# Cutting the loop of a five-stage pipeline at another place on each engine, with a new order of steps

## The chip, the cores and the metric

The kernel runs on one core of a Trainium2 chip. The metric is the device time of one execution in microseconds. Five engines matter: PE (matrix multiply), ACT (activation functions and copies), DVE (vector arithmetic), POOL (GpSimd, elementwise here) and SP, which only issues transfers. Each engine works through its own list of instructions in the order written and waits at counters (semaphores) that others raise. The profile is one execution recorded by the hardware profiler.

## The reference

The input x has 128 sequences of 125 time steps by 128 channels. Five layers follow, each on the 117 x 64 features of a sequence; all but the first add their result to their input and normalise it first:

```python
h = L0_tok(x, ...)                     # 9-tap conv to 64 features, / patch norm, sigmoid gate
h = h + L0_attn(layernorm(h), Q, E)    # 8 heads, causal, linear: (sQ s^T masked) (E s)
h = h + L0_ffn(layernorm(h), ...)      # shared MLP + top 2 of 4 experts (3 layers each)
h = h + L1_attn(layernorm(h), ...)     # softmax attention in windows of 64, relative bias
h = h + L1_ffn(layernorm(h), ...)      # top 2 of 16 experts, then layernorm inside
```

The sequences do not touch each other. The output is h, 128 x 117 x 64 in 32-bit floats.

## The kernel before, in words

The 128 sequences are cut into NG = 32 groups of G = 4, so that a feature-major tile is 64 or 128 rows by N = 468 columns, inside one of the eight PSUM banks. h of all groups stays in SBUF (h_all). The five layers are five stages, A to E, of a software pipeline: in turn t, stage A works on group t, B on t-1, C on t-2, D on t-3 and E on t-4. There are 36 turns.

Each stage is cut into steps, and a step has a part on each engine it needs. `C.mlp_out`, for instance, is 16 matmuls on PE (L621) and one copy to SBUF with bias on ACT (L798). The table ORDER (L76) lists for each engine, by hand or by a planner outside the file, in which order it goes through its parts within a turn. `run` (L378) walks this list: turns 0 to 4 and 32 to 35, in which not all stages are active, are written out; turns 5 to 31 are one hardware loop (`Fori`) on each engine. `Counts` (L121) gives the counter values to wait for, as constants or as registers computed from the loop variable. SP has its own small loop (L414): load of group t, then store of group t-4.

Steps that matter below, in the order in which they feed each other at the end of a turn and the start of the next:

- A.conv (L459), A.conv_fold, A.conv_out (L990): the convolution; DVE writes h. A.center (DVE L934, ACT L726), A.variance (DVE L945, POOL L1157), A.normalise (DVE L948, writing at L952): the normalisation of stage B's input. A.center reduces (L929) and subtracts (L931) on DVE; ACT squares (L735); DVE reduces (L946); POOL adds epsilon and raises to -1/2 (L1160, L1162: `rstd`); DVE multiplies (L952 or L958).
- C.h2.1 (PE L603, ACT L840, DVE L1081, which writes `hid`), C.h2_shared (ACT L844), C.mlp_out (PE L621, ACT L798), C.r_out (PE L554, DVE L1011, which adds stage C's result to h).
- E.normalise2 (DVE L1125 to L1136): final scaling of stage E's result into `y_out`, which SP stores.
- B.to_features (PE L444, transposes of `normed`; ACT L750, `keys`), B.state, B.query.0 to .3 (PE L496, ACT L780 `queries`), B.omega (PE L518), B.zed. B.to_features waits for A.normalise and, since it writes PSUM bank 0, for C.r_out of the turn before.
- D.center (same instructions as A.center, on stage D's input, which C.r_out completes), D.to_features (PE L444 into bank 2, ACT L750 `feats`), D.window_q and .window_k (PE L579, L580). For stages C, D, E a split into a high part (ACT L742) and a low part (POOL L1168, `parts`) lies between normalise and to_features.
- E.expert_in.j, E.expert_out.j (PE L579/L690/L694, ACT L889/L898, DVE L1108, POOL L1201), eight pairs of experts.

Of the kernel before, what the change touches and what calls it, by code (L numbers as in the profile page):

```python
# [25 lines left out]
B, LX, CIN, TAPS, F = 128, 125, 128, 9, 64  # L26
L = LX - TAPS + 1
G = 4
NG = B // G
# [17 lines left out]
STAGES = 5  # L47
# [13 lines left out]
def offsets(widths):  # L61
    at, out = 0, {}
    for name, n in widths.items():
# [11 lines left out]

ORDER = {  # L76
    "pe": (
        "B.to_features.0 B.state.0 B.query.0 B.query.1 B.query.2 D.to_features.0 B.query.3 D.window_q.0 "
        "D.window_k.0 B.omega.0 E.to_features.0 D.window_v.0 E.gate.0 B.zed.0 E.expert_in.0 D.score.0 B.omega.1 "
        "E.expert_in.1 D.flip.0 D.score.1 B.zed.1 E.weights.0 D.mix.0 E.expert_out.0 B.r.0 E.expert_in.2 D.flip.1 "  # L80
        "E.expert_out.1 D.score.2 E.expert_in.3 E.expert_out.2 D.mix.1 B.r_out.0 E.expert_in.4 E.expert_out.3 "
        "D.flip.2 D.score.3 C.to_features.0 E.expert_in.5 D.mix.2 C.gate.0 C.h1_shared.0 E.expert_out.4 "
        "E.expert_in.6 D.flip.3 C.h1.0 E.expert_out.5 E.expert_in.7 C.h1.1 D.mix.3 E.expert_out.6 C.h1.2 C.h1.3 "
        "D.project.0 E.expert_out.7 D.r_out.0 C.weights.0 A.conv_load.0 E.residual.0 C.h2.0 A.conv.0 C.h2.1 "
        "A.conv_out.0 C.h2_shared.0 C.mlp_out.0 C.r_out.0 "
    ),
    "act": (
        "D.center.0 B.to_features.0 B.state.0 E.center.0 B.query.0 D.normalise.0 B.query.1 B.query.2 "
        "D.to_features.0 B.query.3 E.normalise.0 D.window_q.0 D.window_k.0 E.to_features.0 C.center.0 D.window_v.0 "
        "B.zed.0 E.expert_in.0 E.top.0 D.score.0 E.expert_in.1 D.flip.0 E.weights.0 B.zed.1 D.score.1 "  # L90
        "C.normalise.0 E.expert_out.0 E.expert_in.2 E.expert_out.1 D.flip.1 B.r.0 E.expert_in.3 E.expert_out.2 "
        "D.score.2 E.expert_in.4 E.expert_out.3 D.flip.2 C.to_features.0 E.expert_in.5 D.score.3 C.h1_shared.0 "
        "C.soft.0 E.expert_out.4 E.expert_in.6 C.h1.0 D.flip.3 E.expert_out.5 E.expert_in.7 C.top.0 C.h1.1 "
        "E.expert_out.6 C.h1.2 C.h1.3 D.project.0 E.expert_out.7 C.weights.0 A.conv_load.0 C.h2.0 A.conv_fold.0 "
        "E.center2.0 C.h2.1 C.h2_shared.0 A.center.0 C.mlp_out.0 "
    ),
    "dve": (
        "D.center.0 D.variance.0 E.center.0 D.normalise.0 E.variance.0 E.normalise.0 B.omega.0 C.center.0 E.gate.0 "
        "E.top.0 D.score.0 C.variance.0 B.omega.1 E.weights.0 D.score.1 C.normalise.0 D.mix.0 E.expert_out.0 "
        "E.expert_out.1 D.score.2 E.expert_out.2 D.mix.1 B.r_out.0 E.expert_out.3 D.score.3 D.mix.2 C.gate.0 "  # L100
        "C.soft.0 E.expert_out.4 C.top.0 E.expert_out.5 D.mix.3 E.expert_out.6 C.weights.0 E.expert_out.7 "
        "D.r_out.0 A.conv_load.0 A.conv.0 E.residual.0 E.center2.0 C.h2.0 A.conv_fold.0 E.variance2.0 A.conv_out.0 "
        "A.center.0 C.h2.1 A.variance.0 E.normalise2.0 A.normalise.0 C.r_out.0 "
    ),
    "pool": (
        "D.variance.0 D.normalise.0 E.variance.0 E.normalise.0 D.window_k.0 E.weights.0 E.expert_out.0 "
        "C.variance.0 E.expert_out.1 E.expert_out.2 C.normalise.0 E.expert_out.3 E.expert_out.4 E.expert_out.5 "
        "E.expert_out.6 C.weights.0 E.expert_out.7 A.conv.0 E.variance2.0 A.variance.0 "
    ),
}  # L110


def schedule(name, active):

    for word in ORDER[name].split():
        s, step, k = word.split(".")
        if "ABCDE".index(s) in active:
            yield step, "ABCDE".index(s), int(k)


class Counts:  # L121

    def __init__(self, eng, it):
        self.eng, self.it, self.known = eng, it, {}

    def __call__(self, s, per=1, more=None):

        more = per if more is None else more  # L130
        if isinstance(self.it, int):
            return per * (self.it - s) + more
        key = (per, more - per * s)
        if key not in self.known:
            self.known[key] = self.eng.snap(self.it * per + (more - per * s))
        return self.known[key]

    def before(self, s, per=1):
# [11 lines left out]
def tower(nc, x, split_w, plain_w, exact_w, out):  # L150
    with ExitStack() as ctx:  # L151
# [111 lines left out]
        moe = sb("moe", [128, N])  # L263
        y_res = normed[E_ + 1]
        y_out = sb("y_out", [128, GF])


        bank = [ctx.enter_context(nc.psum_tensor(f"bank{i}", [128, 512], F32)) for i in range(8)]
# [108 lines left out]

        def run(eng, name, steps):  # L378

            def iteration(it, active):  # L380
                n = Counts(eng, it)
                for step, s, k in schedule(name, active):
                    if step in steps:
                        steps[step](n, it, s, k)

            for t in range(STAGES):
                iteration(t, range(0, t + 1))
            with eng.Fori(STAGES, NG) as it:
                iteration(it, range(STAGES))
            for t in range(NG, NG + STAGES - 1):  # L390
                iteration(t, range(t - NG + 1, STAGES))

        block = ctx.enter_context(nc.Block())

# [2 lines left out]
        def _(sp):  # L397
# [13 lines left out]
                             per_seq(y_out[tok, :])).then_inc(out_stored, 16)  # L411


            for t in range(STAGES):  # L414
                load(Counts(sp, t), t, A_, 0)
            store(Counts(sp, STAGES - 1), STAGES - 1, E_, 0)
            with sp.Fori(STAGES, NG) as it:
                n = Counts(sp, it)
                load(n, it, A_, 0)
                store(n, it, E_, 0)  # L420
            for t in range(NG, NG + STAGES - 1):
                store(Counts(sp, t), t, E_, 0)
            sp.wait_ge(out_stored, 16 * NG)


# [486 lines left out]
        def _(dve):  # L912
# [21 lines left out]
            def center(n, it, s, k):  # L934
                y = norm_of(s)
                if s == A_:
                    settle()
                else:
                    dve.wait_ge(h_ready[y - 1], n(s))
                    v.nop()  # L940
                center_of(n, y, per_seq(hg(it, s)))

            def variance(n, it, s, k):
# [181 lines left out]
            def normalise2(n, it, s, k):  # L1125
                y = E_ + 1
                dve.wait_ge(ln_rstd[y], n(E_))
                v.tensor_tensor(per_seq(normed[y][tok, :]), per_seq(centered[y][tok, :]), over_f(rstd[y][tok, :]), ALU.mult)  # L1128
                settle()
                v.tensor_tensor(per_seq(normed[y][tok, :]), per_seq(normed[y][tok, :]), over_b(pl("gamma", rows=tok), F), ALU.mult)  # L1130
                settle()
                v.tensor_tensor(per_seq(normed[y][tok, :]), per_seq(normed[y][tok, :]), over_b(pl("beta", rows=tok), F), ALU.add)  # L1132
                settle()
                dve.wait_ge(out_stored, n(E_, 16, 0))
                v.nop()
                v.tensor_tensor(y_out[tok, :], normed[y][tok, :], hg(it, E_), ALU.add).then_inc(out_made, 1)  # L1136

            run(dve, "dve", {"center": center, "variance": variance, "normalise": normalise, "conv_load": conv_load,
# [164 lines left out]
```

## Time and profile before

| | |
|---|---|
| median of 3 runs | 2522.77 us (2521.85 to 2529.84) |
| profiled execution | 2525.77 us, span 2524.0 us |
| PE busy | 2238.1 us, 89% of the span |
| DVE, ACT, POOL busy | 1404.9, 1313.3, 727.4 us (56%, 52%, 29%) |
| mean granted PE clock | 0.876 of 2.4 GHz |
| moved by DMA | 17.04 MB, mean 7 GB/s |

A busy PE is not one at its peak, as matmuls overlap in the records. "PE" rows are matmuls and transposes, "PEld" rows the loading of their weights. The number in front of a timeline row is its start in us from the beginning of the span, the second its duration (of several merged instructions, of the whole). A bracket at the end gives the idle time just before and what ended it.

### The profile page before, as it was taken

The page shows a single profiled execution, that of the slowest core. Times are in us where ns is not written, and L with a number is a line of the kernel's source. Part 1 is how long each engine was busy: PE and PEld are TensorE (multiplying, and loading weights), DVE is VectorE, ACT ScalarE, POOL GpSimd, SP SyncE. Part 2 cuts the span into 40 slices and gives each one's busy share as a digit, 9 for nine tenths or more (in the row PEclk, how much of TensorE's full clock was granted, in tenths as well). Part 3 has the DMA queues.
Part 4 walks back from the last instruction along what each step waited for, and adds up shares of the span by engine and source line. Part 5 has one row for each costly group of instructions (what it writes and reads, how often), then busy time and mean ns, then how long its engine had stood idle before and what let it go on. Part 6 is the DMA issues. An engine that isn't in the chain of part 4 may idle for free. (4 is left out here: it accounts for less than half of the span.)

```text
span 2524.0 us, 40011 instructions
## 1 busy us (share of the span) xinstructions
PE 2238.1 (89%) x12960; PEld 1259.6 (50%) x12960; DVE 1404.9 (56%) x3684; ACT 1313.3 (52%) x2692; POOL 727.4 (29%) x880
## 2 busy tenths in 40 slices
PE   4689999999999999999999999999999999999774
PEld 2345455455555455555545555555555554555442
DVE  2245555665556565555566565556655555656553
ACT  2235555555555555555555554555555555555442
POOL 1012333232223322232332333332332232233222
PEclk7678988998888998889899898889988888999787
DMA  2000000000000000000000000000000000000000
GB/s 81 5 5 5 7 7 6 6 0 6 6 6 6 6 6 0 6 6 6 6 6 1 5 6 6 6 6 6 0 6 6 6 6 6 3 3 3 3 3 4
DMA packets 32021, 17.04 MB, mean 7 GB/s; under 512 B 15600, under 2 KB 31600, under 8 KB 31728
## 3 DMA queue, kind: packets, MB, share of 16 engines
q1 hardware_dynamic: 31984, 16.58, 2.3%
q8 instruction: 19, 0.31, 0.1%
q14 instruction: 18, 0.15, 0.0%
HBM read 12.75 MB, written 3.83 MB: 7 GB/s over the span
## 5 line engine op out<-in xcount | busy, mean ns | idle before, releaser
L1201 POOL TENSOR_TENSOR moe<-moe,pair_out 128x468 f32<-128x468 f32 x192 | 227.4, 1184 | 412.0 <-DVE pair_out L1108 412.0
L889 ACT ACTIVATE hid_e<-bank,plain 128x468 f32<-128x468 f32 x512 | 305.6, 649 | 69.5 <-PE bank L580 66.9
L579 PE MATMUL bank<-feats,split_hi 128*128 128x468 f32 x736 | 329.1, 447 | 6.9 <-ACT hid L834 4.6
L1108 DVE TENSOR_TENSOR pair_out<-pair_out,bank 128x468 f32<-128x468 f32 x256 | 164.2, 642 | 253.5 <-ACT pair_out L898 253.5
L580 PE MATMUL bank<-feats,split_lo 128*128 128x468 f32 x736 | 293.0, 398 | 0.0
L694 PE MATMUL bank<-hid_e,plain 128*64 128x468 f32 x1024 | 259.1, 585 | 0.0
L898 ACT ACTIVATE pair_out<-bank,plain 128x468 f32<-128x468 f32 x256 | 166.0, 649 | 136.6 <-PE bank L694 136.0
L579 PEld LDWEIGHTS bank<-feats,split_hi 128*128 128x128 f32 x736 | 147.7, 201 | 178.5 <-issue 157.6
L1003 DVE TENSOR_TENSOR omega<-bank,plain 128x512 f32<-128x512 f32 x128 | 82.2, 684 | 239.8 <-PE bank L518 239.8
L496 PE MATMUL bank<-keys,plain 64*128 64x468 f32 x256 | 182.7, 898 | 30.9 <-ACT keys L750 24.5
L1162 POOL TENSOR_TENSOR rstd<-var_eps,minus_half 117x4 f32<-117x4 f32 x160 | 173.8, 1086 | 22.7
L518 PE MATMUL bank<-queries,keys 64*64 64x256 f32 (+1 forms) x1024 | 158.2, 533 | 3.6 <-ACT zed L790 2.3
L580 PEld LDWEIGHTS bank<-feats,split_lo 128*128 128x128 f32 x736 | 150.2, 204 | 11.9
L1185 POOL TENSOR_TENSOR k_head<-k_win,plain 128x512 f32<-128x512 f32 x128 | 129.8, 1046 | 42.0 <-ACT k_win L850 42.0
L735 ACT ACTIVATE normed<-centered 117x256 f32<-117x256 f32 x160 | 66.2, 414 | 145.0 <-DVE centered L931 145.0
L1160 POOL TENSOR_TENSOR var_eps<-var,eps_tile 117x4 f32<-117x4 f32 x160 | 35.3, 221 | 366.4 <-DVE var L946 366.4
L1095 DVE RECIPROCAL inv_sum<-bank 128x128 f32<-128x128 f32 x128 | 122.2, 955 | 26.8 <-PE bank L662 26.8
L644 PE MATMUL bank<-k_head,q_bd 128*128 128x512 f32 x256 | 136.5, 615 | 0.2 <-POOL k_head L1185 0.2
L1178 POOL TENSOR_TENSOR w_parts<-weight,w_parts 117x64 fp32r<-117x64 f32 (+1 forms) x64 | 17.4, 272 | 410.9 <-ACT w_parts L820 410.9
L690 PE MATMUL bank<-w_feats,exact 128*128 128x468 f32 x256 | 110.2, 430 | 25.9 <-DVE pair_out L1108 23.3
L750 ACT ACTIVATE feats<-bank 128x468 fp32r<-128x468 f32 x96 | 53.9, 562 | 142.2 <-PE bank L444 142.1
L1087 DVE TENSOR_REDUCE neg_max<-bank 128x8 f32<-128x512 f32 x128 | 88.3, 690 | 55.9 <-PE bank L645 55.9
(171 smaller groups left out, 4442.3 us busy)
## 6 DMA issues: line engine op xcount, KB each, us to landing
x_in<-x_dram SPq DMA_DIRECT2D x32, 250.0 KB
out_dram<-y_out SPq DMA_DIRECT2D x32, 117.0 KB
h_all<-split_dram SPq DMA_DIRECT2D x1, 1792.0 KB, 7.3
plain<-plain_dram SPq DMA_DIRECT2D x1, 1696.0 KB, 10.9
h_all<-exact_dram SPq DMA_DIRECT2D x1, 960.0 KB, 12.7
```

What stands on the lines that cost most here:

```text
L496: mm(bank[p % 2][:, 0:N], pl("q0", p * 128, 128, rows=rows), feats[B_][rows, 0:N], start=True, stop=True).then_inc(q_psum, 1)
L518: last = mm(bank[par][HB * c:HB * c + m, pair_half(b)], feats[B_][rows, b * L + c * HB:b * L + c * HB + m], asked(rows, b, c), start=True, ...
L579: mm(to, hi(name, at, 128), v, start=True, stop=False)
L580: return mm(to, lo(name, at, 128), v, start=False, stop=True)
L644: mm(bank[2][:, :], q_bd[:, b * 128:(b + 1) * 128], k_head[:, b * 512:(b + 1) * 512], start=True, stop=False)
L694: last = mm(bank[7][64 * i:64 * i + 64, 0:N], pl("w2e", e * F, F), hid_e[e % 4][:, :], start=True, stop=True)
L889: fn(hid_e[e % 4][:, :], bank[4 + e % 2][:, 0:N], ACT.Relu, bias=pl("b1e", e, 1)).then_inc(e_relu[e % 4], 1)
L898: fn(pair_out[j % 4][:, :], bank[7][:, 0:N], ACT.Identity, bias=pl("b2e", j, 1)).then_inc(e_taken[j % 2], 1)
L1108: v.tensor_tensor(pair_out[j % 4][:, :], pair_out[j % 4][:, :], bank[6][:, 0:N], ALU.mult)\
L1162: g.tensor_tensor(rstd[y][tok, :], var_eps[y][tok, :], minus_half[tok, :], ALU.pow).then_inc(ln_rstd[y], 1)
L1185: last = g.tensor_tensor(k_head[:, b * 512:(b + 1) * 512].rearrange("f (h k) -> f h k", h=NH1), k_win[:, b * WS:(b + 1) * WS].unsqueeze(1) ...
L1201: g.tensor_tensor(moe[:, :], moe[:, :], pair_out[j % 4][:, :], ALU.add).then_inc(e_added[j % 2], 1)
```

## The change

Each entry of ORDER may carry how many turns ahead (+) or behind (-) its group is counted. `run` passes the shifted turn number to the step, and a written-out turn leaves out steps whose group does not exist. The unrolled turns go from FIRST = -2 to 5 and from 30 to 36, with a loop of 24 turns between, from 6 to 29. Since the engines meet only at counters, a label that all entries of a list share moves nothing but the cut: PE's list now starts with D.project and its end of turn (labelled -1), ACT's with D.window_q, DVE's with E.normalise2, POOL's with E.expert_out.1. Steps of different labels at a list's ends can pass each other across the turn's border. SP goes through the same `run`, with A.load two turns ahead of E.store.

The order inside the lists is new as well. The wait in `center` is now carried by a one-element memset on DVE instead of a nop, and the nop ahead of the write of `y_out` is gone. No computation is added or left out. The diff, without most of the table:

```diff
 ORDER = {
     "pe": (
-        "B.to_features.0 B.state.0 B.query.0 B.query.1 B.query.2 D.to_features.0 B.query.3 D.window_q.0 "
...
+        "D.project.0-1 D.r_out.0-1 C.weights.0-1 A.conv_load.0-1 E.residual.0-1 C.h2.0-1 A.conv.0-1 C.h2.1-1 "
...
+    "sp": (
+        "A.load.0+2 E.store.0 "
     ),
...
-def schedule(name, active):
+def schedule(name):
 
     for word in ORDER[name].split():
         s, step, k = word.split(".")
-        if "ABCDE".index(s) in active:
-            yield step, "ABCDE".index(s), int(k)
+        ahead = int(k[1:] or 0)
+        yield step, "ABCDE".index(s), int(k[0]), ahead
+
+
+TURNS = [s - ahead for name in ORDER for _, s, _, ahead in schedule(name)]
+FIRST, LAST = min(TURNS), max(TURNS)
+STEADY = LAST + 1
...
-            def iteration(it, active):
-                n = Counts(eng, it)
-                for step, s, k in schedule(name, active):
+            def iteration(it):
+                counts = {}
+                for step, s, k, ahead in schedule(name):
+                    if isinstance(it, int) and not 0 <= it + ahead - s < NG:
+                        continue
                     if step in steps:
-                        steps[step](n, it, s, k)
-
-            for t in range(STAGES):
-                iteration(t, range(0, t + 1))
-            with eng.Fori(STAGES, NG) as it:
-                iteration(it, range(STAGES))
-            for t in range(NG, NG + STAGES - 1):
-                iteration(t, range(t - NG + 1, STAGES))
+                        n = counts.setdefault(ahead, Counts(eng, it, ahead))
+                        steps[step](n, it + ahead if ahead else it, s, k)
+
+            for t in range(FIRST, STEADY):
+                iteration(t)
+            with eng.Fori(STEADY, NG + FIRST) as it:
+                iteration(it)
+            for t in range(NG + FIRST, NG + LAST):
+                iteration(t)
...
-                    v.nop()
+                    v.memset(pause[:, :], 0.0)
...
-                v.nop()
```

Three places of the new order follow, as the built programs have them. A number behind a name is its buffer: for `normed`, `centered`, `var`, `rstd`, `total`, `parts` and `feats`, 1 is stage B's input, 2, 3, 4 those of C, D, E, and 5 the second normalisation in E. REGISTER_ALU and COMPARE_AND_BRANCH close the loop; the rows behind them are the first of the next turn. Line numbers of after are 9 higher (8 from L1136 on).

ACT at the end of a turn, before: A.center's square stands ahead of C.mlp_out's copy to `hid1`.

```order
L844 ACTIVATE hid2<-bank0,plain 128x468
L735 ACTIVATE normed1<-centered1 117x256
L798 ACTIVATE hid1<-bank1,plain 128x234
L388 REGISTER_ALU
L388 COMPARE_AND_BRANCH
L735 ACTIVATE normed3<-centered3 117x256
L750 ACTIVATE keys<-bank0 128x468
L775 ACTIVATE state<-bank1 64x4x64 x2
L735 ACTIVATE normed4<-centered4 117x256
L780 ACTIVATE queries<-bank0 128x4x117
L742 ACTIVATE parts3<-normed3 117x4x64
L780 ACTIVATE queries<-bank1 128x4x117
```

ACT there, after: the copy first, then the squares of stages B and D, and `keys`.

```order
L853 ACTIVATE hid2<-bank0,plain 128x468
L807 ACTIVATE hid1<-bank1,plain 128x234
L744 ACTIVATE normed1<-centered1 117x256
L744 ACTIVATE normed3<-centered3 117x256
L759 ACTIVATE keys<-bank0 128x468
L784 ACTIVATE state<-bank1 64x4x64 x2
L751 ACTIVATE parts3<-normed3 117x4x64
L744 ACTIVATE normed2<-centered2 117x256
L744 ACTIVATE normed4<-centered4 117x256
L788 REGISTER_ALU
L789 ACTIVATE queries<-bank0 128x4x117
```

The square of `normed1` moved behind the copy, and C.center and E.center (`normed2`, `normed4`) moved ahead of the first `queries`.

DVE at the end of a turn, before: A.center, C.h2.1 (`hid2`), A.variance, E.normalise2, A.normalise, C.r_out (`h_all` from bank 0).

```order
L929 TENSOR_REDUCE total1<-h_all 117x4
L931 SCALAR_TENSOR_TENSOR centered1<-total1,h_all 117x256
L1081 TENSOR_TENSOR hid2<-hid2,bank1 128x468
L946 TENSOR_REDUCE var1<-normed1 117x4
L1128 TENSOR_TENSOR normed5<-centered5,rstd5 117x256
L1130 TENSOR_TENSOR normed5<-normed5,plain 117x256
L1132 TENSOR_TENSOR normed5<-normed5,plain 117x256
L1134 ISA
L1136 TENSOR_TENSOR y_out<-normed5,h_all 117x256
L952 TENSOR_TENSOR normed1<-centered1,rstd1 117x512
L1011 TENSOR_TENSOR h_all<-bank0,h_all 117x2x2x64
```

DVE there, after (left out at the dots: the loop's end and the first three instructions of E.normalise2).

```order
L1090 TENSOR_TENSOR hid2<-hid2,bank1 128x468
L938 TENSOR_REDUCE total1<-h_all 117x4
L940 SCALAR_TENSOR_TENSOR centered1<-total1,h_all 117x256
...
L1144 TENSOR_TENSOR y_out<-normed5,h_all 117x256
L955 TENSOR_REDUCE var1<-normed1 117x4
L1020 TENSOR_TENSOR h_all<-bank0,h_all 117x2x2x64
L949 MEMSET pause 1x1
L938 TENSOR_REDUCE total3<-h_all 117x4
L940 SCALAR_TENSOR_TENSOR centered3<-total3,h_all 117x256
L961 TENSOR_TENSOR normed1<-centered1,rstd1 117x512
```

C.h2.1 moved ahead of A.center, E.normalise2 ahead of A.variance, and A.normalise (`normed1`) behind C.r_out and D.center (`total3`, `centered3`).

PE at the start of stage B's work, before: B.to_features, B.state, B.query.0 to .2, D.to_features (`parts3`), B.query.3, D.window_q and .window_k.

```order
L444 MATMUL bank0<-plain,normed1 128x117 x4
L485 MATMUL bank1<-normed1 64x64 x8
L496 MATMUL bank0<-keys,plain 128x468
L496 MATMUL bank1<-keys,plain 128x468
L495 ISA
L496 MATMUL bank0<-keys,plain 128x468
L444 MATMUL bank2<-plain,parts3 128x117 x4
L495 REGISTER_ALU
L496 MATMUL bank1<-keys,plain 128x468
L579 MATMUL bank3<-feats3,split_hi 128x468
L580 MATMUL bank3<-feats3,split_lo 128x468
```

PE there, after.

```order
L453 MATMUL bank0<-plain,normed1 128x117 x4
L494 MATMUL bank1<-normed1 64x64 x8
L505 MATMUL bank0<-keys,plain 128x468
L505 MATMUL bank1<-keys,plain 128x468
L453 MATMUL bank2<-plain,parts3 128x117 x4
L588 MATMUL bank3<-feats3,split_hi 128x468
L589 MATMUL bank3<-feats3,split_lo 128x468
L588 MATMUL bank2<-feats3,split_hi 128x468
L589 MATMUL bank2<-feats3,split_lo 128x468
L504 REGISTER_ALU
L505 MATMUL bank0<-keys,plain 128x468
L504 REGISTER_ALU
```

D.to_features and the window products moved ahead of B.query.2 and .3; E.to_features and D.window_v (not in the first piece, where they follow B.omega.0) stand ahead of B.omega.0.

## Rows read from the trace of the kernel before

**Rows 1.** Page, section 1: busy us (share of the span) xinstructions of each engine.

```profile
PE 2238.1 (89%) x12960; PEld 1259.6 (50%) x12960; DVE 1404.9 (56%) x3684; ACT 1313.3 (52%) x2692; POOL 727.4 (29%) x880
```

**Rows 2.** Windows, one turn each (stretch, us, busy us (instructions) by engine, clock, DMA).

```profile
1151.02:1223.13 72.11, 66.42 (x405) 37.29 (x406) 43.75 (x115) 40.68 (x85) 22.59 (x28) 0.93 0.02 5
1223.13:1298.29 75.16, 69.46 (x406) 39.64 (x406) 43.74 (x115) 40.79 (x85) 22.61 (x28) 0.89 0.02 5
```

**Rows 3.** Windows inside the two turns: around and in the stretch of low clock.

```profile
1169.20:1179.50 10.30, 10.00 (x31) 4.45 (x31) 1.49 (x4) 4.63 (x11) 5.03 (x8) 0.52 0.01 3
...
1232.00:1241.20 9.20, 5.67 (x44) 2.87 (x42) 6.98 (x17) 3.57 (x9) 3.41 (x5) 1.00 0.14 37
1241.20:1258.30 17.10, 16.80 (x65) 9.95 (x68) 5.49 (x17) 6.80 (x17) 6.81 (x9) 0.51 0.01 2
...
1237.60:1241.40 3.80, 2.93 (x24) 1.53 (x24) 2.04 (x6) 2.24 (x6) 1.47 (x2) 1.00 0.35 92
```

**Rows 4.** Waits: engine line waited for: total us, times, longest.

```profile
PE bank L621 <- DVE hid L1081: 48.4, 30, 1.6
...
PE bank L573 <- POOL w_parts L1178: 28.9, 33, 2.1
...
PE bank L690 <- DVE pair_out L1108: 23.3, 37, 1.4
```

**Rows 5.** Lines of PE, each shape apart (busy, mean ns | idle before, releasers).

```profile
L496 PE MATMUL bank<-keys,plain 64*128 64x468 f32 x256 | 182.7, 898 | 30.9 <-ACT keys L750 24.5 <-ACT queries L780 6.5
...
L444 PE MATMUL bank<-plain,normed 117*128 117x117 f32 x128 | 20.6, 285 | 25.8 <-DVE h_all L1011 15.5 <-DVE normed L952 10.3
```

**Rows 6.** Timeline of DVE at a turn's end (start, us, line, operands [idle <-releaser]).

```profile
1232.75 0.42 DVE L929 TENSOR_REDUCE total<-h_all 117x4 f32 x1
...
1233.59 0.64 DVE L1081 TENSOR_TENSOR hid<-hid,bank 128x468 f32<-128x468 f32 x1
1234.15 0.42 DVE L946 TENSOR_REDUCE var<-normed 117x4 f32<-117x256 f32 x1
...
1236.07 0.43 DVE L1136 TENSOR_TENSOR y_out<-normed,h_all 117x256 f32<-117x256 f32 x1 [0.17 <-issue]
1236.41 0.68 DVE L952 TENSOR_TENSOR normed<-centered,rstd 117x512 f32<-117x512 f32 x1
1237.15 0.42 DVE L1011 TENSOR_TENSOR h_all<-bank,h_all 117x256 f32 x1
1237.75 0.42 DVE L929 TENSOR_REDUCE total<-h_all 117x4 f32 x1 [0.17 <-DVE h_all L1011]
```

**Rows 7.** Timeline of ACT, same place.

```profile
1232.69 0.65 ACT L844 ACTIVATE hid<-bank,plain 128x468 f32<-128x468 f32 x1 [1.14 <-PE bank L610]
1233.70 0.42 ACT L735 ACTIVATE normed<-centered 117x256 f32<-117x256 f32 x1 [0.36 <-DVE centered L931]
1236.12 0.46 ACT L798 ACTIVATE hid<-bank,plain 128x234 f32<-128x234 f32 x1 [2.01 <-PE bank L621]
...
1239.10 0.54 ACT L750 ACTIVATE keys<-bank 128x468 f32<-128x468 f32 x1
...
1244.63 0.56 ACT L750 ACTIVATE feats<-bank 128x468 fp32r<-128x468 f32 x1 [0.41 <-PE bank L444]
```

**Rows 8.** Timeline of PE, same place.

```profile
1237.63 0.62 PE L444 MATMUL bank<-plain,normed 117*128 117x117 f32 x4 [0.52 <-DVE h_all L1011]
...
1239.69 1.70 PE L496 MATMUL bank<-keys,plain 64*128 64x468 f32 x4 [0.83 <-ACT keys L750]
...
1243.55 1.04 PE L444 MATMUL bank<-plain,parts 117*128 117x117 f32 x4
...
1248.24 2.28 PE L518 MATMUL bank<-queries,keys 64*128 64x256 f32 x10
```

**Rows 9.** Timeline of POOL, same place.

```profile
1235.11 1.16 POOL L1162 TENSOR_TENSOR rstd<-var_eps,minus_half 117x4 f32<-117x4 f32 x1
...
1242.32 0.73 POOL L1168 TENSOR_TENSOR parts<-normed,parts 117x256 fp32r<-117x256 f32 x1 [0.99 <-ACT parts L742]
```

## What was predicted

> **What bounds the kernel now.** I read the page's engine shares first: PE is busy 89% of the span, no other engine above 56% [rows 1]. So the order of the other engines matters only where it makes PE wait. Next the run cut into turns of the pipeline, from one A.conv_load to the next; the reader should see two kinds [rows 2]. In each four turns of the middle, two last 75.1 to 75.2 us, one 74.5 and one 72.1, mean 74.2 us. The difference is the granted clock of TensorE, 0.89 against 0.93. Cut finer, the clock is 1.00 at a turn's end, falls to its lower level (0.50, 1.2 GHz) soon after the end and comes back 17.1 us later in a long turn, 10.3 us later in a short one [rows 3]. That prices a microsecond of low clock: (75.16 - 72.11)/(17.1 - 10.3) = 0.45 us of turn. Ahead of each fall stands the one thin place of PE: from 1232.0 to 1241.2 it is busy 5.67 of 9.20 us [rows 3].
>
> What makes it thin is in the waits of PE [rows 4, 5], per turn: 48.4/30 = 1.6 us for DVE's `hid` before C.mlp_out, 28.9/33 = 0.9 us for POOL's `w_parts`, 23.3/37 = 0.6 us for DVE's `pair_out`, 30.9/32 = 1.0 us for `keys` and `queries`, 25.8/32 = 0.8 us before B.to_features. The three timelines of one turn's end show why [rows 6 to 8]. It is a chain: DVE `hid` L1081, PE C.mlp_out, ACT L798, PE C.r_out, DVE L1011, PE B.to_features, ACT `keys`, PE B.query. Beside it runs the normalisation of stage B's input, which before is off the path: its square on ACT at 1233.70 is done 2 us before L798.
>
> **The change part by part.** No matmul, activation or transfer is added or removed. The labels +1, +2, +3, -1 mostly only say where an engine's loop body is cut, since each engine runs its own list and meets the others at semaphores. What counts is the row of steps that results.
>
> (a) *C.h2.1 ahead of A.center on DVE.* L1081 starts at 1232.75 where L929 stood, not at 1233.59: 0.84 us earlier [rows 6]. ACT's L844, which C.mlp_out also needs, ends at 1233.34 [rows 7], as L1081 now does. PE's C.mlp_out, ACT's L798 and C.r_out all come 0.84 us earlier: L798 at 1235.28 to 1235.74, and C.r_out, which before fills the 0.57 us between the end of L798 and L1011, ends at about 1236.3.
>
> (b) *A.center behind C.mlp_out on ACT, and E.normalise2 ahead of A.variance on DVE.* The square L735 of stage B's input now waits behind L798, so it ends at 1236.15 instead of 1234.12. On DVE, A.center (0.84 us, as in (a)), the loop cut (0.17) and E.normalise2 (1.93 us, from the end of L946, 1234.15 + 0.42, to that of L1136, 1236.50) fill 1233.39 to 1236.3, then A.variance runs. From L946's start to the end of `rstd` on POOL are 2.12 us (1234.15 to 1236.27) [rows 6, 9], so `rstd` is there at 1238.4. D.center, now ahead of A.normalise, fits in that gap and costs nothing more (its cover is POOL's 2.12 us). L952 takes 0.68 us: 1239.1. B.to_features starts at 1239.17 instead of 1237.63. The wait removed in (a) is turned into a larger one: PE stands 2.9 us there instead of 0.5 [rows 8]. Bounds: if ACT reached A.center in time, -0.84 us; if DVE is also late by its loop cut and its store wait, +2.2. I take +1.54.
>
> (c) *The first wait for `keys` goes.* Before, ACT is held at D.center's square until 1239.10 and copies `keys` late [rows 7]; now D.center is ahead of B.to_features by more. B.to_features to `keys` to B.query.0 is 0.62 + 0.6 us, so query.0 starts at 1240.4 instead of 1239.7. Of the +1.54, +0.7 is left. Queries 0 and 1 take 1.7 us [rows 8] and end at 1242.1.
>
> (d) *D.to_features and D.window_q directly behind B.query.1, B.query.2 and .3 after them.* D.center's step starts 0.6 us after L1011's start, and the low parts are done at 1243.05, 5.3 us later [rows 6, 9]. Now C.r_out runs at 1236.7, which gives 1242.6, plus up to 0.68 for A.normalise in front: 1242.9. PE waits 0.8 us, where before it came at 1243.55 with the data ready. D.window_q then needs ACT's copy: 1243.55 to 1245.19 is 1.64 us, of which the transposes cover 1.0 [rows 7, 8]; 0.6 us of wait, before covered by B.query.3. Both together: bounds 0 and +2.2, taken +1.4, less the 0.15 us by which the second wait for `queries` shrinks. At the end of B.query.3 and window_k, the point that is 1248.24 before, PE is then 0.7 + 1.4 - 0.15 = 1.95 us late.
>
> (e) *Third part of the turn.* C.top no longer stands ahead of E.expert_out.5 on DVE: the 0.6 us for `pair_out` mostly go. C.weights on ACT is behind D.project, which now follows E.expert_out.7 on PE; 0.9 us of waiting become about 0.6 + 0.1. E.top's exponential stands behind D.score.0 on ACT, and B.omega.1 waits 0.25 us for `zed`. Sum -0.5 (bounds -1.3 and +0.8).
>
> (f) *Loop cut, pauses, SP.* DVE's cut costs at most 0.17 us (L1011 ends at 1237.57, D.center starts at 1237.75) [rows 6], PE's is hidden in the 0.52 us wait. Now PE's lies between E.expert_out.7 and D.project: 0 to 0.5 us, taken 0.1 with (e). Three small memsets replace nops, in DVE's idle time. SP issues the load of two turns ahead before the store, so a store waits for the next turn's conv_load. A load and a store issued together are over in about 5 us (DMA share 0.35 until 1241.4, then 0.01) [rows 3]; the store is needed some 11 us after that point. Cost 0.
>
> (g) *The low clock.* PE arrives 1.95 us late inside the low stretch. If the clock returns at the same time as before, 1.95 us of work moves to full clock, which gives 0.98 back; if it returns after the same work, nothing comes back. I take the middle, -0.5.
>
> Sum per turn: +1.95 - 0.5 - 0.5 = +0.95 us. All but the first of 32 groups' turns have this seam: 31 x 0.95 = +29 us. The profiled execution took 2525.77 us, so 2555; it lies 3.0 us over the median 2522.77, so 2552 us. Bounds per turn -1.3 and +3.0, or -40 and +93 us.
>
> **The rivals.** *The low stretch gets shorter (faster).* That some turns have 10.3 us of it with the same list shows that small shifts decide. If every turn became a short one, 74.2 falls to 72.1, -2.1; with +1.45 of waits and nothing else, -0.65 x 31 = -20: 2503; with (b) at its lower half, 2485. For it: query.2, query.3, window_q and window_k now run unbroken. Against: two new gaps right before them.
>
> *The low stretch gets longer (much slower).* With 2.9 us of standstill the clock can fall at B.to_features rather than at query.1, 3 to 4 us earlier: 3.5 x 0.45 = +1.6 us a turn, 0.95 + 1.6 = 2.55, x 31 = +79: 2602. For it: the gap. The Trainium skill ("TensorE: Matmul & The Clock Gate", "HAM oscillation — how this bites in real kernels") says that a wait repeated in every tile throttles the clock in every tile; by that rule, the trace agrees, since each turn has its fall. The same page's "Part 4: PE-mode transpose" has it that transposes do not count as work for the clock as other matmuls do; no row here shows that alone, and D.to_features between two waits would be such a place.
>
> *The waits cancel (no change).* If (b) is +0.7 and (d) +0.7 because my 2.12 us hide slack, the sum is within 0.2 us a turn: 2520 to 2530.
>
> *The seam hides, the rest counts (faster).* If DVE and ACT are ahead at the seam, (b) is -0.84 and (e) -0.9: -1.2 x 31 = -37: 2486. For it: (a) is real. Against: ACT cannot pass L798.
>
> *The store blocks DVE (slower).* If load plus store took over 11 us, L1136 would stop DVE at the seam; 5 us over would be 5 x 27 = +135: 2658. Against: rows 3.
>
> **How the numbers follow.** Forecast (2535 to 2578) 0.43; longer low stretch 0.14; store 0.01; no change 0.12; shorter low stretch 0.20; seam hidden 0.10. A measurement tells 0.3% (7.6 us) from nothing. Slower 0.58, same 0.12, faster 0.30. The range is 2490 to 2605; the forecast's own is 2535 to 2578.
>
> **What would show it.** Timeline at a turn's end: C.mlp_out about 0.8 us after C.h2_shared, then a wait of 2.5 to 3 us at B.to_features ended by DVE `normed` (A.normalise), with ACT's square behind the result copy. In PE's waits, `normed` by DVE should total 80 to 95 us, `hid` by DVE fall from 48 to about 25, and D.to_features wait for POOL `parts` some 25 us. Turns of 75 to 76 us. I am wrong if B.to_features still waits about 0.5 us, or if the turn changes by the clock column alone.

## The result and the profile after

The change made the kernel faster: 2484.32 us (median of 4 runs, 2484.15 to 2485.12) against 2523.62 us of before beside it (4 runs); ratio 0.9841, 95% interval 0.9823 to 0.9858. The forecast was 2552 us, slower, with a range of 2490 to 2605; the measured time lies below that range. The profiled execution took 2484.38 us, its span is 2482.6 us against 2524.0. PE's busy time fell from 2238.1 to 2149.9 us with the same 12960 matmuls, and its mean granted clock rose from 0.876 to 0.901. That pair is the first thing to see: the same work took less time on the engine, so it ran faster, and the waits around it need not have become shorter.

Waits of PE after (columns as in [rows 4]):

```profile
PE bank L453 <- DVE normed L961: 91.9, 32, 5.2
PE bank L588 <- ACT hid L843: 29.2, 31, 2.6
PE bank L630 <- ACT hid L853: 26.6, 32, 0.8
PE bank L453 <- POOL parts L1176: 23.4, 3, 11.6
PE bank L563 <- ACT probs_t L807: 22.2, 32, 0.7
PE bank L588 <- ACT feats L759: 20.8, 32, 0.7
...
PE bank L699 <- DVE pair_out L1117: 4.2, 7, 1.4
...
PE bank L582 <- POOL w_parts L1186: 3.3, 2, 2.1
```

The wait for A.normalise, 0.3 us a turn before [rows 5: 10.3 us in 32], is 91.9/32 = 2.9 us. `hid` before C.mlp_out fell from 1.6 to 0.8 us and is now ended by ACT [rows 4]. `feats` before D.window_q costs 0.65 us, `probs_t` before D.r_out 0.7, `pair_out` and `w_parts` are all but gone. One wait nobody forecast: C.h1.3 waits 0.9 us for ACT's `hid` L843. D.to_features waits only in the first turns, while the pipeline fills (23.4 us in 3, before 23.0 in 3).

The turns, one A.conv_load to the next, three in a row that repeat through the loop (columns as in [rows 2]):

```profile
1208.84:1281.41 72.57, 65.36 (x406) 37.46 (x406) 43.48 (x118) 40.85 (x85) 22.50 (x28) 0.93 0.02 5
1281.41:1353.88 72.47, 65.20 (x406) 37.26 (x406) 43.48 (x118) 40.58 (x85) 22.42 (x28) 0.93 0.02 5
1353.88:1427.28 73.40, 66.36 (x406) 38.40 (x406) 43.45 (x118) 40.71 (x85) 22.42 (x28) 0.91 0.02 5
```

A mean of 72.8 us stands against 74.2 before, with clock 0.91 to 0.93 against 0.89 and 0.93 [rows 2]. Inside the first of them:

```profile
1215.90:1225.10 9.20, 5.00 (x31) 2.90 (x32) 7.17 (x19) 2.48 (x5) 1.41 (x3) 1.00 0.00 0
1225.10:1235.30 10.20, 9.55 (x38) 5.22 (x38) 2.46 (x7) 6.46 (x15) 5.90 (x7) 0.50 0.00 0
1235.30:1281.40 46.10, 43.74 (x307) 24.82 (x306) 29.06 (x79) 28.55 (x58) 12.51 (x15) 1.00 0.00 0
```

Here is the answer to [rows 3]. The thin place ahead of the fall has become thinner (5.00 us of PE work in 9.20, before 5.67), but the low clock lasts 10.2 us where it lasted 17.1 in most turns of before (13.7 us in every third turn, the one with clock 0.91). The seam follows, to be laid beside [rows 6 to 8]. DVE: C.h2.1, A.variance, C.r_out, A.normalise.

```profile
1218.00 0.63 DVE L1090 TENSOR_TENSOR hid<-hid,bank 128x468 f32<-128x468 f32 x1
...
1221.80 0.41 DVE L955 TENSOR_REDUCE var<-normed 117x4 f32<-117x256 f32 x1
1222.13 0.42 DVE L1020 TENSOR_TENSOR h_all<-bank,h_all 117x256 f32 x1
...
1223.68 0.69 DVE L961 TENSOR_TENSOR normed<-centered,rstd 117x512 f32<-117x512 f32 x1 [0.18 <-POOL rstd L1170]
```

ACT: C.h2_shared, C.mlp_out, the square of A.center, `keys`.

```profile
1218.12 0.65 ACT L853 ACTIVATE hid<-bank,plain 128x468 f32<-128x468 f32 x1 [1.14 <-PE bank L619]
1220.75 0.46 ACT L807 ACTIVATE hid<-bank,plain 128x234 f32<-128x234 f32 x1 [1.98 <-PE bank L630]
1221.11 0.41 ACT L744 ACTIVATE normed<-centered 117x256 f32<-117x256 f32 x1
...
1225.15 0.56 ACT L759 ACTIVATE keys<-bank 128x468 f32<-128x468 f32 x1 [1.19 <-PE bank L453]
```

PE: C.r_out, B.to_features, B.query.0 and .1, D.to_features, B.query.2 and .3.

```profile
1221.26 0.48 PE L563 MATMUL bank<-plain,hid 128*117 128x128 f32 x2 [0.55 <-ACT hid L807]
1224.52 0.59 PE L453 MATMUL bank<-plain,normed 117*128 117x117 f32 x4 [2.78 <-DVE normed L961]
...
1226.08 2.86 PE L505 MATMUL bank<-keys,plain 64*128 64x468 f32 x4
1228.87 1.04 PE L453 MATMUL bank<-plain,parts 117*128 117x117 f32 x4
...
1232.42 1.93 PE L505 MATMUL bank<-keys,plain 64*128 64x468 f32 x4
```

ACT's square stands at 1221.11 behind the copy L807, DVE's variance at 1221.80, and B.to_features starts 2.8 us after C.r_out. The four matmuls of B.query.0 and .1 took 1.70 us before the fall [rows 8]; here they run at 1.2 GHz and take 2.86 us: the fall has moved ahead of the queries.

### The profile page after: what moved, and what is told of

Same layout as the page of the kernel before. It is cut to its first block and busy times, and to the rows that moved or that the text cites. A ratio compares the mean times of both kernels' runs of the same rounds, so it can differ in the third digit from the quotient of the medians.

```text
span 2482.6 us, 39864 instructions
## 1 busy us (share of the span) xinstructions
PE 2149.9 (87%) x12960; PEld 1227.8 (49%) x12960; DVE 1397.2 (56%) x3780; ACT 1312.5 (53%) x2692; POOL 723.4 (29%) x880
## 5 line engine op out<-in xcount | busy, mean ns | idle before, releaser
L588 PE MATMUL bank<-feats,split_hi 128*128 128x468 f32 x736 | 336.8, 458 | 51.0 <-ACT hid L843 29.2
L505 PE MATMUL bank<-keys,plain 64*128 64x468 f32 x256 | 153.6, 1055 | 0.0
L798 ACT ACTIVATE zed<-bank 128x512 f32<-128x512 f32 x64 | 38.5, 602 | 195.1 <-PE bank L546 195.1
L527 PE MATMUL bank<-queries,keys 64*64 64x256 f32 (+1 forms) x1024 | 116.6, 412 | 10.9 <-ACT queries L789 4.9
L1176 POOL TENSOR_TENSOR parts<-normed,parts 117x256 fp32r<-117x256 f32 x96 | 71.0, 739 | 140.6 <-ACT parts L751 140.6
```

Of the source, the lines that this page charges most:

```text
L505: mm(bank[p % 2][:, 0:N], pl("q0", p * 128, 128, rows=rows), feats[B_][rows, 0:N], start=True, stop=True).then_inc(q_psum, 1)
L588: mm(to, hi(name, at, 128), v, start=True, stop=False)
```

## The experiments

Two numbers are read from every run: the time, and the microseconds of low clock in the whole execution, as 2 x (1 - mean clock) x span, since the trace shows two levels of the clock, 1 and 0.5. For before that is 2 x 0.124 x 2524.0 = 626 us, for after 492 us.

Four words are used below. The *frame* is the new way of cutting the loops, with the memsets for nops; the *seam* is the end of a turn up to B.to_features; the *head* is the steps from B.to_features to E.gate; a *filler* is a matmul whose result nobody reads, put where PE waits.

| kernel | median us | ratio to before (95%) | mean clock | low clock, us |
|---|---|---|---|---|
| after | 2484.3 | 0.984 (0.982 to 0.986) | 0.901 | 492 |
| cut_only | 2465.7 | 0.980 (0.974 to 0.987) | 0.901 | 487 |
| seam_old | 2458.0 | 0.977 (0.973 to 0.982) | 0.931 | 338 |
| head_old | 2548.1 | 1.013 (1.008 to 1.018) | 0.877 | 624 |
| before_gap | 2558.4 | 1.017 (1.012 to 1.022) | 0.867 | 680 |
| memset_only | 2538.7 | 1.002 (1.001 to 1.004) | 0.872 | 650 |
| cut_sp_old | 2468.1 | 0.976 (0.974 to 0.979) | 0.907 | 456 |
| head_only | 2457.5 | 0.970 (0.968 to 0.973) | 0.924 | 374 |
| cut_dve | 2503.4 | 0.993 (0.991 to 0.995) | 0.889 | 555 |
| cut_rest | 2526.6 | 1.003 (1.001 to 1.005) | 0.886 | 570 |
| filled | 2431.5 | 0.961 (0.959 to 0.962) | 0.969 | 151 |
| before_filled | 2365.9 | 0.939 (0.936 to 0.941) | 0.963 | 174 |
| filled_best | 2379.0 | 0.943 (0.940 to 0.945) | 0.946 | 257 |
| after_filled | 2414.0 | 0.954 (0.952 to 0.957) | 0.967 | 159 |
| cut_filled | 2363.0 | 0.935 (0.932 to 0.938) | 0.960 | 189 |

Before itself moved between 2500.5 and 2534.9 us over these runs, so kernels are compared through their ratios to the executions of before that ran beside them, 1% being 25 us. The clock columns are of the one profiled execution, which was not always a typical one: cut_sp_old shows 0.907 where its other three executions had 0.894 to 0.900, and cut_rest 0.886 where its other nine had 0.873 to 0.880.

**The cut, the seam, the head.** Two theories stood against each other on why the clock came back sooner: the long standstill itself, or the order of the steps behind it.

*cut_only*: the lists of before, rotated so that each engine's loop is cut about where after cuts it. The table of before, for example on PE, became

```diff
-"B.to_features.0 B.state.0 ... C.h1.3 D.project.0 E.expert_out.7 ... C.r_out.0"
+"D.project.0-1 E.expert_out.7-1 ... C.r_out.0-1 B.to_features.0 ... C.h1.3.0"
```

> The order of before in the new frame: loop cut at the same steps as after, SP's load two turns ahead, memsets for nops. Theory gap (the 2.9 us standstill ahead of B.to_features moves the fall of the clock ahead of the queries, and the stretch of low clock that follows is short for that) and theory order (the new order of steps behind B.query.1 brings the clock back sooner, the standstill only costs): both expect the time of before, 2515 to 2530 us, with 15.4 us of low clock a turn. Theory cut (the other cut of the loop or SP's order brings the gain): about 2484 us.

Measured: 2465.7 us. Both theories fell, and theory cut, which named the cause, was 18 us too high. Without one step in another order, the new frame alone gave 2.0%, no less than the whole change (the intervals overlap).

*seam_old*: after with the old end of turn.

```diff
 act: C.h2_shared
-C.mlp_out A.center
+A.center C.mlp_out
 dve:
-C.h2.1 A.center | E.normalise2 A.variance C.r_out D.center A.normalise
+A.center C.h2.1 | A.variance E.normalise2 A.normalise C.r_out D.center
```

> After, with the end of the turn as before: A.center's square ahead of C.mlp_out on ACT; A.center, C.h2.1, A.variance, E.normalise2, A.normalise, C.r_out, D.center on DVE. The wait for A.normalise falls from 2.9 to about 0.5 us a turn. Theory order: the low clock stays 10 to 14 us a turn and the waits saved come on top, 1.5 x 31 = 46 us, so 2430 to 2455 us. Theory gap: the fall comes at query.1 again and lasts 15 to 17 us, 2510 to 2540 us.

Measured: 2458.0 us, low clock down by a third. Theory gap had 2510 to 2540 us, theory order 2430 to 2455; without the standstill the clock gains more, not less. But by the ratios the saving is 0.67% or 17 us, not 46, because another wait appears in PE's waits:

```profile
PE bank L455 <- POOL parts L1178: 80.4, 33, 11.6
PE bank L632 <- DVE hid L1092: 47.9, 30, 1.6
```

D.to_features, now that B.query.0 and .1 run at full clock, waits (80.4 - 23)/30 = 1.9 us for its low parts. Low clock is cheap here: the turns of this kernel differ little in time, whatever their clock.

```profile
1268.28:1340.17 71.89, 63.35 (x406) 36.01 (x406) 43.48 (x118) 40.65 (x85) 22.89 (x28) 0.95 0.02 5
1411.94:1483.40 71.46, 62.92 (x406) 35.62 (x406) 43.47 (x118) 40.58 (x85) 22.87 (x28) 0.98 0.02 5
```

The first has 6.8 us of low clock, the second 3.4: 0.43 us of turn for 3.4 us, 0.13 each, where the prediction took 0.45.

*head_old*: after with the steps from B.to_features to E.gate in the old order.

```diff
 pe: B.to_features B.state B.query.0 B.query.1
-D.to_features D.window_q D.window_k B.query.2 B.query.3 E.to_features D.window_v B.omega.0
+B.query.2 D.to_features B.query.3 D.window_q D.window_k B.omega.0 E.to_features D.window_v
```

(ACT and DVE accordingly.)

> After, with the steps from B.to_features to E.gate in the order of before on PE, ACT and DVE, the turn's end as in after. Theory gap: the low clock stays 10 to 14 us a turn, 2475 to 2495 us. Theory order: the standstill stays 2.5 to 2.9 us and the low clock is back at 15 to 17 us, 2540 to 2580 us.

Measured: 2548.1 us, the time forecast for after, and the low clock of before. Every turn of it has the same long stretch, one of them:

```profile
1247.20:1264.30 17.10, 15.67 (x60) 8.24 (x61) 4.88 (x13) 7.45 (x17) 8.25 (x11) 0.50 0.00 0
```

With this seam, the new order of the head is worth 2.9% or 73 us. The waits of after are no shorter than those of head_old, and it has 132 us less of low clock.

*before_gap*: the standstill alone, put into before.

```diff
 # POOL, behind the power that makes stage B's rstd
+for i in range(3):
+    last = g.tensor_tensor(held[tok, 4*i:4*i+4], eps_tile[tok, :], minus_half[tok, :], ALU.pow)
+last.then_inc(seam, 1)
 # PE, B.to_features
+pe.wait_ge(seam, n(s))
```

> Before, all orders as they were, with one thing added: three more powers on POOL behind stage B's rstd, for whose end PE's B.to_features waits. They end about 3.2 us after rstd, near 1239.5 in the turn of the shown rows, so the standstill grows from 0.5 to about 2.4 us. Theory gap: fall ahead of the queries, low clock down to 10 to 14 us a turn, 2480 to 2525 us although nothing was made shorter. Theory order: 1.0 to 1.9 us a turn more, 2550 to 2585 us.

Measured: 2558.4 us. Theory gap is out. The line that shows the added wait:

```profile
PE bank L448 <- POOL held L1169: 90.1, 32, 7.4
```

The standstill grew from 0.5 to 90.1/32 = 2.8 us. That cost 1.7% or 43 us, 1.4 us a turn: less than 2.3, since the wait for `keys` went, as in step (c) of the prediction. The low clock did not shrink (680 us against 626): every turn from 300 to 2200 us now has a stretch of 17.1 us.

**What in the frame does it, and is it the clock.**

*memset_only*: before with `v.memset(pause[:, :], 0.0)` for the `v.nop()` in `center` and without the other nop.

> Before with the two nops on DVE replaced as in after (a memset of one element carries the wait in center, the other nop gone), loop cut, orders and SP as before. Theory cut (the gain of the new frame is that the loop's end no longer stands between C.r_out and D.center, so PE's wait for keys is 0.2 us shorter and the clock comes back sooner): 2515 to 2530 us. Theory pause (the nops cost it): 2455 to 2480 us.

Measured: 2538.7 us, 0.24% above before (0.07 to 0.42), 9 us over the range of theory cut; the pause theory is out.

*cut_sp_old*: cut_only with `"A.load.0 E.store.0"` for `"A.load.0+2 E.store.0"`.

> The run with the order of before in the new frame, but with SP's load one turn ahead again, load of group t and then store of group t-4. Theory cut: as that run, 2453 to 2478 us. Theory transfers (load and store in the seam slow ACT or DVE there, and the new frame takes the load away from it): back to 2515 to 2530 us.

Measured: 2468.1 us, as cut_only. SP's order costs or gains nothing that can be told. So the cut of the loops is what remains of the frame.

*head_only*: cut_only with the new head (the reverse of the diff under head_old).

> The order of before in the new frame, with only the steps from B.to_features to E.gate in the new order on PE, ACT and DVE. Theory order (this part of the order sets how soon the clock returns): low clock 3 to 7 us a turn, as in the run with the old turn's end, and 2450 to 2475 us. If the new middle of the turn is needed as well: low clock 10 us or more and 2480 us or more, since D.to_features now makes PE wait 1.9 us.

Measured: 2457.5 us. The new middle of the turn is not needed for it. But it is only 0.6% or 15 us under cut_sp_old, which ran beside the same executions of before. With the old, tighter seam the new head does save low clock (0.924 to 0.932 in its four executions against 0.894 to 0.907), and it pays for that in waits: D.to_features waits (78.1 - 23)/30 = 1.8 us.

```profile
PE bank L455 <- POOL parts L1178: 78.1, 33, 11.6
```

*filled*: seam_old with unread matmuls in PE's waits.

```diff
+def fill(n, it, s, k):
+    for i in range(k):
+        mm(bank[7][:, 0:N], hi("w1e", 0, 128), hi("w1e", 0, N), start=True, stop=True)
 pe: ... C.h2_shared
+C.fill.7
 C.mlp_out
+C.fill.2
 C.r_out
+B.fill.2
 B.to_features B.state
+B.fill.2
 B.query.0 B.query.1
+D.fill.8
 D.to_features
+D.fill.3
 D.window_q ...
```

> The run with the old turn's end, plus 24 matmuls of 128 x 468 a turn on PE whose result nobody reads (into bank 7, idle there): 7 ahead of C.mlp_out, 2 of C.r_out, 2 of B.to_features, 2 of B.query.0, 8 of D.to_features, 3 of D.window_q, where PE waits anyway. If the clock is the whole of it, PE never falls to 1.2 GHz in the loop: 5 us of low clock a turn go, at 0.45 us each 2.3 us x 31 = 70 us, less up to 30 for fillers that overrun: 2380 to 2430 us. If the low clock is not what costs: 2458 to 2500 us.

Measured: 2431.5 us; no fall of the clock between 300 and 2200 us. The direction is right, the size 1.5 us short of the range. Every turn now lasts 70.9 us at clock 1.00, against a mean of 71.8 in seam_old: 0.9 us a turn came back, not 2.3, in line with the low price of low clock in seam_old. Whether some of the 24 fillers overrun their waits as well was not taken apart.

```profile
1323.65:1394.55 70.90, 67.84 (x429) 39.39 (x430) 43.44 (x118) 40.49 (x85) 22.89 (x28) 1.00 0.02 5
```

**Which cut, and fillers in before.**

*cut_dve*: cut_only with PE, ACT, POOL and SP as before, so only DVE's list begins with A.variance and labels the rest +1. *cut_rest*: the complement.

> The order of before in the new frame, with only DVE's loop cut moved (to ahead of A.variance); PE, ACT and POOL are cut at the turn's end as before, SP as before. Theory DVE cut (the branch between C.r_out and D.center delays D.center's square on ACT and so keys by 0.2 us): PE waits 0.6 us for keys, low clock near 10 us a turn, 2450 to 2480 us. If another engine's cut does it: 2515 to 2540 us.

> The complement: PE, ACT and POOL cut where after cuts them, DVE cut at the turn's end as before, all orders of before. Theory DVE cut: keys wait 0.8 us, low clock 15 us or more a turn, 2515 to 2540 us. Otherwise 2450 to 2480 us.

Measured: 2503.4 and 2526.6 us. Neither is the whole, and the two do not add up to it: -0.7% and +0.3% against the -2.0% of both together. The waits of PE for `keys` go down in steps: before 24.5 us in 30 [rows 5], cut_rest 22.5, cut_dve 20.8, cut_only 18.7. The low clock of the profiled executions goes down with them (626, 570, 555, 487 us), but for cut_rest that execution is the fastest of ten (2502.8 to 2535.6 us); the clock of the others is that of before. The row of PE's waits in cut_rest:

```profile
PE bank L506 <- ACT keys L760: 22.5, 30, 0.8
```

Two neighbouring turns in the same execution of cut_rest, in the columns of [rows 2], then their stretches of low clock:

```profile
1278.39:1350.31 71.92, 66.42 (x405) 37.26 (x406) 43.74 (x118) 40.63 (x85) 22.58 (x28) 0.93 0.02 5
1350.31:1425.41 75.10, 69.58 (x406) 39.63 (x406) 43.75 (x118) 40.75 (x85) 22.57 (x28) 0.89 0.02 5
...
1296.90:1307.10 10.20, 10.20 (x33) 4.73 (x33) 1.60 (x5) 4.30 (x10) 5.50 (x7) 0.50 0.00 0
1368.60:1385.70 17.10, 17.01 (x68) 10.07 (x68) 5.64 (x19) 6.40 (x17) 6.67 (x8) 0.50 0.00 1
```

Both turns wait 0.78 us for `keys`, and both run the same instructions. From the second on, ten turns in a row last 75.1 us; most of those ahead of it last 72. So the shorter wait for `keys` is not by itself what brings the clock back sooner. What does differ is where in the turn the clock falls: 18.5 us behind A.conv_load in the first, 18.2 in the second; in before it is 18.6 for the stretch of 10.3 us (windows of 0.1 us put that fall at 1169.6, a little behind the start of its window in [rows 3]) and 18.2 for the one of 17.1. That goes together; that the one sets the other is not shown.

In cut_dve:

```profile
PE bank L504 <- ACT keys L758: 20.8, 30, 0.7
```

In cut_only:

```profile
PE bank L508 <- ACT keys L762: 18.7, 30, 0.6
```

*before_filled*: before, its own frame and order, with 14 fillers: `C.fill.7` ahead of C.mlp_out, `C.fill.2` of C.r_out, `B.fill.2` of B.to_features, `B.fill.3` of B.query.0.

> Before, with its own frame and order, plus 14 unread matmuls of 128 x 468 a turn in the places where PE waits at the seam: 7 ahead of C.mlp_out, 2 of C.r_out, 2 of B.to_features, 3 of B.query.0. Theory clock (before loses its time to 15.4 us of low clock a turn at 0.45 us each, 6.9 us a turn): 6.9 x 31 = 214 us less, plus up to 20 for fillers that overrun, 2310 to 2350 us. If the low clock costs only what after regained from it: 2440 to 2480 us.

Measured: 2365.9 us, 6.1% under before, by added work. Two turns of it:

```profile
1004.88:1072.94 68.06, 65.32 (x420) 37.65 (x420) 44.34 (x115) 40.58 (x85) 22.84 (x28) 1.00 0.02 6
1209.02:1281.48 72.46, 69.69 (x419) 40.20 (x420) 43.76 (x115) 40.69 (x85) 22.61 (x28) 0.93 0.02 5
```

The expected range was 2310 to 2350 us, so the time lies 16 us above it. Four turns of five now last 68.06 us at full clock; one of five still has a fall and lasts 72.46. Against the long turn of before, 75.16 [rows 2], 17.1 us of low clock cost 7.1 us, 0.42 us each; the prediction had 0.45. The fillers do not delay the seam: B.to_features starts 14.50 us behind A.conv_load here, as it does in before.

*filled_best*: cut_only with C.h2.1 ahead of A.center, E.normalise2 moved behind E.normalise and C.r_out ahead of A.normalise on DVE, and fillers 4, 2, 5, 2 at the same four places.

> The order of before in the new frame with C.h2.1 ahead of A.center on DVE (part (a) of the change), E.normalise2 moved out of the seam to behind E.normalise, C.r_out ahead of A.normalise, and 13 fillers a turn (4 ahead of C.mlp_out, 2 of C.r_out, 5 of B.to_features, 2 of B.query.0). Theory clock: no low clock in the loop, and 0.2 to 0.8 us a turn under the filled kernel before: 2295 to 2345 us.

Measured: 2379.0 us, 34 us above the expected range. Its turns at full clock are shorter (67.8 us), but from 800 us on every second one has a fall and lasts 72.1 to 72.2. Which of the three moves or of the filler counts lets the clock fall was not taken apart. One wait of PE that the fillers leave open is A.normalise's, in 29 turns instead of the 2 of before:

```profile
PE bank L456 <- DVE normed L968: 15.2, 29, 4.1
```

**After against before with the clock held up.**

*after_filled*: after with `C.fill.3` ahead of C.mlp_out, `C.fill.2` of C.r_out, `B.fill.9 B.fill.4` of B.to_features, `D.fill.3` of D.window_q. *cut_filled*: cut_only with the fillers of before_filled and one more ahead of B.to_features.

> After with 21 unread matmuls of 128 x 468 a turn where PE waits at its seam: 3 ahead of C.mlp_out, 2 of C.r_out, 13 of B.to_features, 3 of D.window_q. No low clock in most turns. Theory clock (the gain of after is low clock avoided, its order itself only has longer waits, about 0.4 to 1 us a turn in sum): turns of 68.5 to 70 us, 2375 to 2420 us, above the 2366 us of before with fillers. If the new order gains apart from the clock: under 2355 us.

> The order of before in the new frame (cut as after) with 15 fillers a turn: 7 ahead of C.mlp_out, 2 of C.r_out, 3 of B.to_features, 3 of B.query.0. Theory clock: the cut is worth 0.2 us a turn apart from the clock, and one filler more may end the fall that one turn in four still has: 2330 to 2366 us, the best of all. If the cut brings more than clock: under 2320 us.

Measured: 2414.0 and 2363.0 us. With fillers on both sides, the new order is 51 us slower than the old one in the same frame (0.9543 against 0.9349), and the frame is worth nothing that can be told (0.9349 against 0.9386, overlapping intervals). At full clock on both sides a turn differs by 2.5 us, 78 us in 31 turns; it is 51 because cut_filled still has more low clock. The whole change, 1.6% faster without fillers, is 1.6% slower with them (0.9543 against 0.9386). The one filler more in cut_filled did not end the falls: one turn in six still has one and lasts 72.50 us. A turn of after_filled, in the columns of [rows 2]:

```profile
1312.45:1383.06 70.61, 66.91 (x427) 39.22 (x427) 43.42 (x118) 40.53 (x85) 22.59 (x28) 1.00 0.02 5
```

PE's waits in it:

```profile
PE bank L455 <- POOL parts L1182: 46.7, 33, 11.6
PE bank L590 <- ACT hid L849: 29.2, 31, 2.6
```

70.61 us against 68.06, at clock 1.00 both; 68.5 to 70 were expected. D.to_features now waits (46.7 - 23)/30 = 0.8 us; in before_filled it waits as well, (36.5 - 23)/30 = 0.45 us. Here too the fillers do not delay the seam: B.to_features starts 15.68 us behind A.conv_load, as in after.

```profile
PE bank L445 <- POOL parts L1173: 36.5, 33, 11.2
```

## Why the prediction was wrong

The direction was wrong, and nearly every wait was right. The step that failed is (g), the low clock: it was put at -0.5 us a turn, and the traces put it at -3.9.

- Step (a): C.mlp_out's wait was to fall by 0.84 us. It fell from 1.6 to 0.8 us. Right.
- Step (b): B.to_features was to stand 2.9 us, ended by A.normalise. It stands 2.8 to 2.9 us. Right, and so is its cause: A.center's square behind C.mlp_out's copy and DVE's variance behind E.normalise2. seam_old takes both back and is 17 us faster, 0.5 us a turn, where (b) and (c) had said 0.7 net; a new wait for D.to_features and less low clock are in that figure.
- Step (c): `keys` no longer holds PE. Right.
- Step (d): 0.6 us before D.window_q. Right (0.65). 0.8 us before D.to_features: absent in after, where the queries ahead of it run at low clock and cover it, and present as 0.8 us in after_filled. The sign that D.to_features would wait some 25 us in all agrees with the 23.4 us only by chance: they are the fill's, as in before.
- Step (e): `pair_out` and `w_parts` shrank as said, D.r_out waits 0.7. It missed C.top on ACT. That step stood between C.h1.0 and C.h1.1 before too, but with three other steps in between; now it comes directly behind C.h1.0, waits 1.0 us for DVE, and holds up the copy of C.h1.1, for which PE's C.h1.3 waits 0.9 us.
- The sum of these without (g) was +1.45 us a turn. With the missed 0.9 us it is 2.35; at full clock on both sides the turn differs by 70.61 - 68.06 = 2.55 us.
- Step (f) took the new cut as a cost of at most 0.17 us and no gain. With the clock held up it is indeed worth nothing that can be told. But in cut_only the new frame went with a wait for `keys` 0.2 us shorter, 139 us less of low clock and 2.0% less time.
- Step (g) failed. It let the low stretch keep its length and asked only what part of the 1.95 us delay would fall into it. The stretch is not a given: in the same seam it is 17.1 us with the old head and mostly 10.2 us with the new one (head_old against after, 73 us apart).
- The first rival, that the low stretch gets shorter, named the right mechanism. It priced the whole of it with the step from 74.2 to 72.1 us and put 1.45 us of waits on top, which gave 2503 us; its 2485, beside the measured 2484, needed (b) at its lower half, and (b) was not. What it left out is that low clock has no fixed price: part of the waits lies inside the low stretch and costs nothing there.
- The range was set narrower than the sum's own bounds: -40 us from 2522.8 is 2483, and the range began at 2490.

The books of one turn, from turns of the traces. At full clock before needs 68.06 us (before_filled) and after 70.61 (after_filled): the change costs 2.55. The low clock, 15.4 us of it a turn, adds 74.2 - 68.06 = 6.1 us to before, or 0.40 for each microsecond. In after it is 11.4 us a turn (10.2, 10.2 and 13.7), and it adds 72.8 - 70.6 = 2.2 us, or 0.19 each. So low clock gave back 3.9 us a turn where (g) had 0.5, and 3.9 - 2.55 = 1.35 us, times 31, is 42 us; measured were 39. At 0.45 each, the 4 us less of low clock would have been 1.8 us. The rest is that a microsecond of it costs less than half in after. One wait that it covers there is D.to_features' (0.8 us, of which before hides 0.45 as well); which others do was not taken apart. The two turns at full clock hold 14 and 21 fillers. They delay neither seam, but that those ahead of D.window_q cost nothing is not shown, and what they cost would be counted here as order.

Open is what sets the length of a low stretch, and so what in the head brings the clock back sooner. Both orders hold the same matmuls; the new one has D.window_q, .window_k, B.query.2 and .3 in one row, the old one has a transpose step between the queries. No run tried them one by one. The Trainium skill ("TensorE: Matmul & The Clock Gate", "Part 4: PE-mode transpose") says that transposes do not count as work for the clock as other matmuls do. That would fit, but no run here tests it alone. Also not shown is which of PE's, ACT's or POOL's cuts makes up the part that cut_dve lacks, or whether any one does. Within one execution of cut_rest the clock went over from short to long stretches with nothing changed in the program.

## What to carry to other kernels

If the profile shows two levels of clock, the low microseconds are a term of the sum like any wait. Their number is not a constant, and neither is their price: forecast a change of order as a range over the lengths that the low stretches already have in the trace, and expect a low stretch that covers waits to cost less. Look for the thin place ahead of each fall; cheap unread matmuls in a bank that is idle there were worth 6% here, three to four times what re-ordering brought, and they also show what an order is worth by itself. Compare orders only at equal clock, or a step that makes PE wait longer can look like a gain.

## What the runs showed of the hardware

- The length of the low stretches differs with one program and one wait ahead of it: in one execution of cut_rest, with 0.78 us of wait for `keys` in both turns, it was 10.2 us and then 17.1 us, PE being busy 17.01 of the 17.10. Over ten executions that program took 2502.8 to 2535.6 us.
- What a microsecond of low clock costs depends on what it covers: 0.40 us in before, 0.19 in after, 0.13 between two turns of seam_old.
- Idle time ahead of the fall does not by itself set how long it lasts: 2.8 us of it went with mostly 10.2 us of low clock in after, and with 17.1 us in head_old.
- 14 matmuls a turn more, 2156.4 us of busy time for 13408 matmuls, took less PE time than 12960 did before (2238.1 us).
